# A state-space scan whose sum over states moves from GpSimd to identity matmuls on TensorE

**Profiler page.** How to read it: one execution, slowest core, us unless ns; L and a number is a source line. 1 busy time by engine, 2 the same in 40 slices (tenths; PEclk the granted TensorE clock), 3 DMA queues, 4 the chain that set the end, 5 groups by cost and what they waited for, 6 DMA issues and landing times.

```text
span 3848.9 us, 54876 instructions
## 1 busy us (share of the span) xinstructions
PE 3139.2 (82%) x17528; PEld 1323.2 (34%) x17528; DVE 2664.3 (69%) x5187; ACT 1682.5 (44%) x2192; POOL 381.5 (10%) x327
## 2 busy tenths in 40 slices
PE   4599999899974444465999998999748999999996
PEld 1133444366641000121444343666521222222224
DVE  7677777255547999886777772555578887878843
ACT  1045555633215555310555555332101666666673
POOL 5100000000001333350000000000040000000001
PEclk8589999999986555575999998999865999999997
DMA  3300110000000000022010000000060011111000
GB/s 86 88 17 17 25 25 17 1 1 0 0 10 0 0 0 0 16 57 78 17 25 25 17 17 1 1 0 1 6 148 19 20 25 30 30 28 30 18 5 26
DMA packets 63563, 89.03 MB, mean 23 GB/s; under 512 B 11240, under 2 KB 38376, under 8 KB 62568
## 3 DMA queue, kind: packets, MB, share of 16 engines
q1 hardware_dynamic: 63320, 85.86, 9.0%
HBM read 59.87 MB, written 22.54 MB: 21 GB/s over the span
## 4 chain that ended last, share of the span: by engine, by line
PE 61%; DVE 22%; issue 9%; POOL 3%; ACT 2%; SPq 1%; DMA 1%; DVEq 0%; POOLq 0%; ACTq 0%
PE psum L394 15%; PE psum L461 13%; PE psum L732 11%; PE psum L488 9%; DVE q_stack L1191 6%; PE psum L721 6%; DVE m_max L526 5%; DVE m_max L528 4%; DVE q_stack L1186 2%; ACT e_t L619 2%; PE psum L397 1%; PE psum L492 1%; PE psum L202 1%; PE psum L427 1%; PE psum L903 1%
## 5 line engine op out<-in xcount | busy, mean ns | idle before, releaser
L619 ACT ACTIVATE e_t<-psum 128x1024 f32<-128x1024 f32 (+3 forms) x1280 | 1105.0, 897 | 711.6 <-PE psum L488 383.2
L394 PE MATMUL psum<-k_stack,q_stack 96*128 96x512 bf16 (+3 forms) x2560 | 883.3, 379 | 181.5 <-DMA k_stack<-k_dram 69.5
L526 DVE TENSOR_REDUCE m_max<-psum 128x1 f32<-128x512 f32 (+3 forms) x1536 | 792.7, 554 | 317.4 <-PE psum L394 173.5
L528 DVE TENSOR_REDUCE m_max<-psum 128x4 f32<-128x512 f32 x1024 | 650.0, 686 | 154.8 <-PE psum L394 147.6
L488 PE MATMUL psum<-q_stack,k_stack 120*128 120x512 bf16 (+4 forms) x2560 | 719.2, 352 | 32.3 <-issue 22.9
L461 PE MATMUL psum<-e_t,v_unit 128*9 128x512 f32 (+3 forms) x5120 | 594.0, 535 | 1.1 <-ACT e_t L619 0.7
L394 PEld LDWEIGHTS psum<-k_stack,q_stack 96*128 96x128 bf16 x2560 | 224.7, 98 | 1019.6 <-DVE m_max L528 450.2
L732 PE MATMUL psum<-h_t,k_stack 128*128 128x512 f32 x1024 | 466.9, 600 | 8.5 <-DVE e_t L820 8.5
L820 DVE TENSOR_TENSOR e_t<-e_t,psum 128x512 f32<-128x512 f32 x256 | 175.4, 688 | 289.6 <-ACT e_t L861 288.1
L861 ACT ACTIVATE e_t<-psum 128x512 f32<-128x512 f32 x256 | 152.0, 597 | 498.5 <-PE psum L732 498.4
L488 PEld LDWEIGHTS psum<-q_stack,k_stack 97*128 97x128 bf16 (+1 forms) x2560 | 242.7, 99 | 235.3 <-ACT e_t L619 72.4
(11 more groups left out here) (164 smaller groups left out, 2497.8 us busy)
## 6 DMA issues: line engine op xcount, KB each, us to landing
q_stack<-q_dram SPq DMA_DIRECT2D x144, 192.0 KB
q_dram<-q_parts SPq DMA_DIRECT2D x120, 128.0 KB, 2.3
k_stack<-k_dram SPq DMA_DIRECT2D x48, 192.0 KB
k_stack<-k_dram SPq DMA_DIRECT2D x96, 48.0 KB
k_stack<-in_w SPq DMA_DIRECT2D x2, 2048.0 KB, 14.5
k_dram<-k_parts SPq DMA_DIRECT2D x24, 128.0 KB
q_stack<-m_t SPq DMA_DIRECT2D x64, 48.0 KB
q_stack<-in_zero_rows SPq DMA_DIRECT2D x3, 768.0 KB
```

Source lines behind the costliest of these rows:

```text
L394: ins = pe.matmul(psum[:, n % 2, 0:w], q_stack[0:SROWS, head, qt * P:(qt + 1) * P], k_stack[0:SROWS, g if causal else head, c * CH:c * CH ...
L526: ins = dve.tensor_reduce(m_max[:, qt, s, c:c + 1], psum[:, n % 2, 0:w], AX.X, ALU.max)
L528: ins = dve.tensor_reduce(m_max[:, qt, s, 4 * c:4 * c + 4], psum[:, n % 2, :].rearrange("p (j k) -> p j k", k=P), AX.X, ALU.max)
L619: act.activation(e_t[:, k % 2, 2 * p:2 * p + 2, off:CH], psum[:, 3 + 2 * p:5 + 2 * p, off:CH], ACT.Exp).then_inc(e_ready, 1)
```

**Old kernel.**

| | before |
|---|---|
| median time, us | 3848.25 |
| span of the profiled execution, us | 3848.9 |
| TensorE busy (PE), us | 3139.2 |
| VectorE busy (DVE), us | 2664.3 |
| ScalarE busy (ACT), us | 1682.5 |
| GpSimd busy (POOL), us | 381.5 |

**Computes.**

```python
dA = exp(soft_clamp(dt[..., None] * A, -8, 8, 0.5))
dB = dt[..., None] * B_param[:, :, None, :]
def step(h, inp):
    h = dAt * h + dBt * xt[..., None]
    h_norm = sqrt(sum(h * h, axis=(1, 2), keepdims=True))
    scale = minimum(20.0 / (h_norm + 1e-8), 1.0)
    h = h * scale
    y = einsum('bdn,bn->bd', h, Ct) + Dp * xt
    return h, y
```

**Patch.** GpSimd's part of the scan is gone. The product with the output row stays on VectorE, and TensorE adds the 16 products of a sequence in banks 6-7 by matmuls with the f32 identity; ScalarE copies the sum to y once a sequence. The input broadcast and product of state n+2 are issued in round n, the output broadcast of state n+1 likewise. Buffers stay as they were. The waits elsewhere on y_added count 1 a sequence instead of 16.

```diff
 def pe_scan(pe):
     with pe.Fori(0, B) as b:
+        def broadcast(row, n, bank, full):
+            for c in range(CPB):
+                ins = pe.matmul(psum[:, bank + c, :], sel[0:96, row + n, :],
+                                bc[0:96, ds(b * S + c * CH, CH)], start=True, stop=True)
+            ins.then_inc(full, 1)
+        def inputs_row(n):
+            pe.wait_ge(u_done, N_ST * b + n)
+            broadcast(0, n, 0, bb_full)
+        def outputs_row(n):
+            pe.wait_ge(hc_done, N_ST * b + n)
+            broadcast(N_ST, n, 2, cb_full)
+        def sum_y(n):
+            if n == 0:
+                pe.wait_ge(y_added, b)
+            pe.wait_ge(hc_done, N_ST * b + n + 1)
+            for c in range(CPB):
+                ins = pe.matmul(psum[:, 6 + c, :], ident[:, :], hc[:, n % 2, c * CH:(c + 1) * CH],
+                                start=n == 0, stop=n == N_ST - 1)
+            ins.then_inc(hc_used, 1)
+        inputs_row(0)
+        outputs_row(0)
+        inputs_row(1)
         for n in range(N_ST):
...
+            if n + 2 < N_ST:
+                inputs_row(n + 2)
+            if n + 1 < N_ST:
+                outputs_row(n + 1)
+            if n >= 1:
+                sum_y(n - 1)
             if n:
                 norm(n - 1)
+        for n in range(N_ST - 1, N_ST):
+            sum_y(n)
         norm(N_ST - 1)
 def act_scan(act):
...
         squares(N_ST - 1)
+        act.wait_ge(hc_used, N_ST * (b + 1))
+        act.activation(seq(y_t, b)..., psum[:, 6:8, :], ACT.Copy).then_inc(y_added, 1)
 def dve_scan(dve):
+        def inputs(n):
+            dve.wait_ge(bb_full, N_ST * b + n + 1)
+            if n >= 2:
+                dve.wait_ge(scan_done, N_ST * b + n - 1)
+            dve.tensor_tensor(two(u_in[:, n % 2, :]), psum[:, 0:2, :], two(seq(dtx, b)), ALU.mult)\
+               .then_inc(u_done, 1)
+        def outputs(n):
+            dve.wait_ge(scan_done, N_ST * b + n + 1)
+            dve.wait_ge(cb_full, N_ST * b + n + 1)
+            dve.wait_ge(hc_used, N_ST * b + max(n - 1, 0))
+            dve.tensor_tensor(two(hc[:, n % 2, :]), psum[:, 2:4, :], two(h_st[:, n % 2, :]), ALU.mult)\
+               .then_inc(hc_done, 1)
+        inputs(0)
+        inputs(1)
         for n in range(N_ST):
...
+            if n + 2 < N_ST:
+                inputs(n + 2)
+            outputs(n)
-def pool_scan(pool):
-    with pool.Fori(0, B) as b:
-        for n in range(N_ST):
-            pool.wait_ge(hc_done, N_ST * b + n + 1)
-       ...
-                ins = pool.tensor_tensor(seq(y_t, b), seq(y_t, b), hc[:, n % 2, :], ALU.add)
-            ins.then_inc(y_added, 1)
```

More of the change, by code:

```diff
@@ L1028, in ssm @@
             sm = (var_ready, stats_ready, h_ready, ht_full, ht_ready)
[L1029 to L1032, removed]
+            (bb_full, cb_full, u_done, da_ready, scan_done, sq_ready, sq_used, c_copied, hc_done, hc_used, y_added, norm_read,
+             flag_ready, s_link, t_link, y_ready, yt_full, yt_read) = signals(
+                tag, "bb_full cb_full u_done da_ready scan_done sq_ready sq_used c_copied hc_done hc_used y_added "
+                "norm_read flag_ready s_link t_link y_ready yt_full yt_read")
             wdt, wbc, a_log = wq[:, 0, :], wk[:, 0, 0:2 * N_ST], wk[:, 1, 0:N_ST]
@@ L1141, in norm @@
                         ins.then_inc(sq_used, 1)
-                    for n in range(N_ST):
[L1144 to L1153, removed]
+                    def sum_y(n):
[9 more added lines that the diff above has]
+                    inputs_row(1)
+                    for n in range(N_ST):
+                        if n + 2 < N_ST:
[4 more added lines that the diff above has]
+                            sum_y(n - 1)
                         if n:
                             norm(n - 1)
+                    for n in range(N_ST - 1, N_ST):
+                        sum_y(n)
                     norm(N_ST - 1)
@@ L1177, in act_scan @@
                     squares(N_ST - 1)
+                    act.wait_ge(hc_used, N_ST * (b + 1))
+                    act.activation(seq(y_t, b).rearrange("p (c t) -> p c t", c=CPB), psum[:, 6:8, :], ACT.Copy)\
+                       .then_inc(y_added, 1)
             def dve_scan(dve):
+                two = lambda a: a.rearrange("p (c t) -> p c t", c=CPB)
                 dve.wait_ge(dt_done, 2 * B)
                 with dve.Fori(0, B) as b:
+                    def inputs(n):
[12 more added lines that the diff above has]
+                    inputs(1)
                     for n in range(N_ST):
                         i = N_ST * b + n
[L1184 to L1187, removed]
                         dve.wait_ge(u_done, i + 1)
@@ L1192, in dve_scan @@
                                                ALU.mult, ALU.add).then_inc(scan_done, 1)
[L1193 to L1197, removed]
+                        if n + 2 < N_ST:
+                            inputs(n + 2)
+                        outputs(n)
+                    dve.wait_ge(scan_done, N_ST * (b + 1))
                     dve.wait_ge(sq_used, N_ST * (b + 1))
@@ L1205, in dve_scan @@
                    .then_inc(flag_ready, 1)
-            def pool_scan(pool):
-                with pool.Fori(0, B) as b:
-                    for n in range(N_ST):
-                        pool.wait_ge(hc_done, N_ST * b + n + 1)
[L1211 to L1216, removed]
-                            ins = pool.tensor_tensor(seq(y_t, b), seq(y_t, b), hc[:, n % 2, :], ALU.add)
-                        ins.then_inc(y_added, 1)
             def dve_end(dve):
-                dve.wait_ge(y_added, N_ST * B)
+                dve.wait_ge(y_added, B)
                 with dve.Fori(0, B) as b:
@@ L1237, in ssm @@
             return ((pe_prep, pe_scan, slow[0], pe_end), (dve_prep, dve_scan, slow[1], dve_end),
-                    (act_prep, act_scan, slow[2]), (pool_prep, pool_scan), (sp_,))
+                    (act_prep, act_scan, slow[2]), (pool_prep,), (sp_,))
         def one_by_one(tag, flag_ready, y_added, sq_used):
```

**Forecast.** The prediction took a loop of TensorE's whole burst plus VectorE's two products as the bound: 64 x 7.4 = 474 us, about 4 us more at four ends, some 490 against 387 us; 3848 + 105 = 3953 us, between 3870 and 4060.

**Outcome.** Slower: a run takes 1.9% more time than it did.

The changed kernel takes 3920.55 us (median of 4, 3918.71 to 3922.86) against 3847.96 us before: ratio 1.0188, 95% interval 1.0174 to 1.0203. The profiled execution spans 3918.5 us, against 3848.9 us before, and is 69.6 us longer.

What follows compares the result with a forecast made beforehand.

Steps and rivals of the forecast that it cites:

- GpSimd's additions stretch the scan; without them VectorE has 4.7 us of work a round, worth 85 us.: Scan rounds on VectorE: scan 3.63 us beside GpSimd's addition, 2.29 us without; 4.7 us a state, 85 us less over 64.
- The change can't have that gain, since the input row comes behind the whole TensorE burst.: TensorE's order: inputs broadcast n+3 comes after outputs broadcast and sums, so a period is all TensorE's work plus two products.
- A round is 6.0 us at full clock, 9.4 us at half clock.: Scan round: TensorE's burst, 3.5 us at full clock or 6.9 us at half, plus 2.5 us for VectorE's products.
- The clock alternates, about 7.4 us a round.: TensorE's clock in scan rounds: long bursts with 2.5 us gaps give a mixture, about 7.4 us a state.
- 64 rounds of 7.4 us in place of 64 of 6.04.: Scan part: 64 states at 7.4 us make 474 us, within some 490 us against 387 before.
- About 4 us more at each sequence end.: Four sequence ends of the scan part: last sums and norm are exposed, about 4 us more at each.
- 5.8 us a state would give 3838 us, the strongest way to the other side.: Scan rounds: clock stays full through gaps, neighbouring work overlaps more, 5.8 us a state, kernel near 3838 us; chance of faster 0.13.

**Why the prediction was right, and which terms were off.**

The forecast was 3953 us (3870 to 4060), slower than before; 3920.55 us was measured, against 3847.96 us before. The main cause of the slower time is the place of the inputs broadcast in TensorE's order. It stands behind the f32 identity products and the norm, so TensorE's whole burst and both of VectorE's products follow one another in a loop, and this loop is lengthened by TensorE's clock, which falls between the bursts. Moving that broadcast alone ahead of the sum and the norm brought the kernel to 3788.64 us, 132 us less and under the time before (ratio 0.9851). The place is late because VectorE's order changed too: the product with the input row now stands right behind the scan, ahead of the product with the output row. In the kernel before it stood behind that product, and with GpSimd's additions nearly gone the last broadcast of the same three on TensorE kept nobody waiting (rounds of 4.72 us). No run puts VectorE's two products back and keeps the sums on TensorE. Set side by side, the runs give an estimate of the parts: GpSimd's additions nearly gone from the kernel before, 71 us less; the sum on TensorE in the better order, 13 us more (3788.64 against 3775.82 us, the latter in one run); the changed kernel's order, 132 us more.

- *GpSimd's additions stretch the scan; without them VectorE has 4.7 us of work a round, worth 85 us.* Right in kind: all 64 scans fell to 2.28 us. The size was somewhat high, since the first two rounds of each sequence already took 4.7 us. With the additions cut to 8 columns the kernel before took 3775.82 us, a gain of 71 us.
- *The change can't have that gain, since the input row comes behind the whole TensorE burst.* Right. VectorE stood idle 139 us ahead of the product with the input row, nearly all of it ended by that broadcast, and with the order changed alone the usual round fell to 4.66 us. With the identity products of states 1 to 14 left out and the order kept, VectorE still waited 0.83 us a round.
- *A round is 6.0 us at full clock, 9.4 us at half clock.* 5.83 and 8.80 us were measured. In a round at half clock the three broadcast and norm pairs took 2.8 us from start to start, not 3.1, and the identity products 3.55 us, not 3.8. An f32 product of 512 columns had been seen to take 1.05 us late in its burst, which for two would be 2.1 us at full clock; the forecast took about 1.9 us, half of the slow time, and 1.88 us was measured.
- *The clock alternates, about 7.4 us a round.* The 48 middle rounds averaged 7.36 us. That the clock would alternate was argued from rows; the 7.4 was picked between 6.0 and 9.4 us with no working, so its hit is luck. Zero matmuls in the gaps, which kept the clock at 1.00, brought the kernel to 3860.96 us, 59.6 us less. The clock's share is thus about 60 us, net of what the zero matmuls cost themselves; with it taken out, the rest of the change about breaks even (ratio to before 1.0037).
- *64 rounds of 7.4 us in place of 64 of 6.04.* This term failed in size. The first two rounds of each sequence have nothing old to sum and took 4.66 us, and the last scan-to-scan step of a sequence, with no input row left to make, 5.43 us. In the kernel before, those rounds took 4.72 and 6.04 us. For these 12 rounds the forecast counted 16 us more; they took 2.9 us less, so 19 us of the miss lie here. In all, the forecast put the scan part at 490 us against 387, a loss of 103 us; it lost 77 us.
- *About 4 us more at each sequence end.* Together with its round of 7.4 in place of 6.04 us, each of four ends was forecast to grow by 5.4 us. The three passages between sequences grew by 4.0 us each (8.29 to 12.26 us), and the first and last scan added 2.8 and 2.2 us: 17 us in place of 21.
- *5.8 us a state would give 3838 us, the strongest way to the other side.* That sum doesn't come out: 64 x 5.8 + 16 is 387 us, no change at all, so 3848 us. In the same way 3848 + 103 is 3951, not 3953 us.
- Behind the scan the kernel became 7.7 us shorter, most of it in blocks that the change doesn't touch; the forecast had nothing there. From the flag to the end the kernel before took 2240.4 us, and 2239.7 us with its additions cut to 8 columns; the changed kernel took 2232.8 us, and its variants 2232.6 us with the broadcast moved, 2237.2 us with the zero matmuls and 2236.0 us with the products left out. So it goes with the changed program and varies among its variants; no run isolates why.

The Trainium skill, TensorE: Matmul & The Clock Gate, Part 1: The HAM clock gate, states that the array runs at 1.2 GHz unless activity lifts it to 2.4 GHz, and that it falls back after idling. The trace agrees on the two levels: the clock reads 0.50 and 1.00 outside the windows in which it turns. It turned both ways within single rounds here, with gaps of 2.45 us between bursts.

**What to carry to other kernels.**

When work is moved to an engine that seems half idle, write down that engine's new order and ask which of its outputs the busy engine waits for first, by the busy engine's own new order too; that one goes ahead of sums that nobody awaits. Here the same instructions in two orders took 3920.55 and 3788.64 us. Then ask what its clock will be at the new rhythm, and count the rounds at the ends of a loop apart from those in the middle.

**What the runs showed of the hardware.**

- A VectorE scan with two SBUF inputs of 128x1024 f32 took 3.63 us beside a GpSimd addition of 2.35 us and 2.29 us without it. The addition began 0.88 us before the scan, so they overlapped for 1.47 us, and the scan took 1.34 us longer: nearly as if it had stood still until the addition ended (an estimate from these rows; GpSimd's spans are rough). The product that reads PSUM and one SBUF tensor was hardly touched: 1.22 us where the addition began during it, 1.21 to 1.23 us elsewhere. The Trainium skill, VectorE: DVE Perf Modes, section Two Vector instructions with no wait between them, states that an instruction with two SBUF tensor inputs reads the second through an interface shared with GpSimd. The runs agree with that: of VectorE's work in the round only the scan has two SBUF inputs, and only it was stretched.
- More TensorE work made a kernel faster: eight added matmuls a round, 1.89 us of TensorE time in a gap, took 59.6 us off, as the granted clock then stayed at 1.00.
- The clock beside TensorE's activity, in stretches of 40 us: 1.00 with TensorE busy 69% and gaps of 1.4 us (the broadcast moved ahead); 0.83 on average at 63% with gaps of 2.45 us (the changed kernel); 0.50 at 57% with gaps of 2.45 us (the identity products left out); 0.50 also at 64% with gaps of only 1.8 us (the kernel before with 8-column additions). So neither the busy share nor the gap alone puts them in order. The bursts at 0.50 were 2.9 us long, those at 1.00 3.3 us; no run separates burst from gap.
